# Steady attention tiles: a group of transposes ahead of the output projection, the gate behind the residual

## The chip, the core and the metric

One core of one Trainium2 chip runs the whole kernel in one launch. The metric is device time in microseconds, the median over the runs of a kernel. TensorE (PE, its weight loads PEld), VectorE (DVE), ScalarE (ACT), GpSimd (POOL) and SyncE (SP) each work through a queue of their own in program order and wait for one another through semaphores.

## What is computed

A block of two parts over x of 2 x 1024 rows by 256, all in float32: gated cross-attention to a context of 77 rows (16 heads of 16), then a gated mixture of 8 experts that takes one expert for each row.

```python
x = x + tanh(g_xattn) * xattn(layernorm(x), ctx)
x = x + tanh(g_ffn) * ffn(layernorm(x))

# xattn: Q, K, V, out are 256x256; scores / 4, causal (k > q is -inf), softmax over 77 keys
out = softmax(Q @ K.T / 4 + mask) @ V
return out.transpose(0, 2, 1, 3).reshape(B, Lq, 256) @ wo.T + bo

# ffn: top-1 of 8 experts, hidden width 1024
probs = softmax(xt @ Wr + br)
gates, idx = max(probs), argmax(probs)
h = relu(layer_norm(xt) @ W1[idx] + b1[idx])
y = (h @ W2[idx] + b2[idx]) * gates
```

## The kernel before

**Stages.** Setup (context, weights, keys and values) takes the first 30 us or so. Then a loop over 16 tiles of 128 rows does the attention, the second layer norm's statistics and the router, and writes every finished row with its gate to a scratch in DRAM. After that the rows are gathered by expert, in slots of 128, and the two expert layers run slot by slot until the end. The change lies in the loop over tiles alone.

**The loop is software-pipelined by hand.** Each engine has its own copy of the loop over n, and in iteration n it does parts of several tiles: the scores of tile n, the softmax's transposes and the attention product of tile n-1, the output projection, residual and row of tile n-2, the router and gate of tile n-3. There is no scheduler: the order of the calls in each engine's loop (POOL from line 472, ACT 659, DVE 1184, PE 1688) is the order in its queue.

**PE, iteration n (from 2 on).** `scores(n)` (line 1536), `transpose_O(n-2)` (1604, two transposes of the normalised product `On` into bank `pA`), `transpose_P(n-1, 0)` (1562, chunks 0 to 3 of the softmax `Pb` into bank T0), `project(n-2)` (1614, `OT` by `wo` into `pB`), `transpose_P(n-1, 1)` (chunks 4 to 7 into bank T1), `transpose_x(n+1)`, `transpose_P(n-1, 2)` (chunks 8 and 9 into T0), `attend(n-1)` chunks 0 to 7 (1588, into `pB`), `query(n+1)`, the last two chunks of `attend`, and `route(n)` (1625, the router's logits of x into T1). All transposes carry line 1509, where the helper stands. `project` waits for ACT's copy of the transposed `On`; the second group of transposes waits for both halves of the exponential and for `dve_xg`, the count of logits that DVE has read out of T1; `attend` waits for the copies of `Pb` and for the residual of the tile before, which reads the same bank `pB`.

**ACT, iteration n.** `copy_OT(n-2)` (614), `copy_PT(n-1, 0)` (602), `exp(n, 0)` (597, half of the heads), `copy_PT(n-1, 1)`, `copy_XX(n+1)`, `copy_PT(n-1, 2)`, `exp(n, 1)`, `query(n+1)`, then `z_row(n-3)` and `x2_row(n-2)` (633 and 625, the two halves of a row to be stored, into `pay`, three slots) and `gate_exp(n-3)`. `x2_row(i)` waits until the store of row i-3 has landed, since it takes the same slot of `pay`.

**DVE, iteration n.** Maximum and subtraction over half of the heads (`smax` 896, `ssub` 902), `resid(n-2)` (924, reads the projection from `pB`), the other half, `stats2(n-2)`, `stats1(n+3)`, `router(n-3)`, `norm(n-1)` (911, three instructions, the last of which at line 921 writes `On`), `normed1(n+2)`, `logits(n-2)`, `x_logits(n)` (937, reads T1), and at the very end `gate(n-3)` (973, two instructions, lines 976 and 980) for the tiles in `GATES_DVE`, which are 0 to 8. So the gates lie at the end of iterations 3 to 11, ahead of the first `smax` of iterations 4 to 12. The later tiles' gates are made by POOL.

**POOL, iteration n.** The roots for the two layer norms, `x_plus_bias(n+2)`, `store_row` (410, a store of 128 rows of 2080 bytes from `pay` to the scratch, line 416, after the gate and ACT's two halves of the row), and steps that turn the biases to bf16. Here `store_row(n-3)` runs for n from 3 to 11, none in iteration 12, and `store_row(n-4)` from 13 on.

Iteration 8 is the first of the second batch, where PE adds the mask to the scores (line 1557); iteration 13 holds the first ranks of the router (line 1636 on), and DVE begins with their table at its end. Below, "tile n" is iteration n of the loop.

Of the kernel before, what the change touches and what calls it, by code (L numbers as in the profile page):

```python
# [23 lines left out]
GATES_DVE = range(0, 9)  # L24
# [44 lines left out]
def flamingo(nc, x, ctx_in, mask, g_x, g_f, wq, bq, wk, bk, wv, bv, wo, bo,  # L69
# [5 lines left out]
    with ExitStack() as ctx:  # L75
# [103 lines left out]
        def cv(name):  # L179
            a, b_ = CONST_AT[name]  # L180
            return cst[:, a:b_]
# [188 lines left out]
        def _(e):  # L370
# [39 lines left out]
            def store_row(i):  # L410
                if i not in GATES_DVE:
                    gate(i)
                e.wait_ge(*gated(i))
                e.wait_ge(g["act_z"], i + 1)
                e.wait_ge(g["act_px2"], i + 1)
                e.dma_start(scratch[128 * i:128 * i + 128, :], pay[:, i % 3, :]).then_inc(rsem[i % 3], 16)
# [55 lines left out]
            for n in range(NT):  # L472
                if n >= 2:
                    rstd2(n - 2)
                if n == 0:
                    e.wait_ge(d["bo"], 16)
                    e.wait_ge(g["act_tg"], 1)
                    e.tensor_scalar(bob[:, :], bob[:, :], tg[:, 0:1], None, ALU.mult).then_inc(g["pool_bo"], 1)
                    rstd1(2)
                    e.wait_ge(g["pool_bo"], 1)  # L480
                    x_plus_bias(0)
                    x_plus_bias(1)
                    e.wait_ge(d["cst"], 16)
                    e.tensor_copy(iotab[:, :], cv("iota128")).then_inc(g["pool_iota"], 1)
                    e.memset(pay[:, :, 513:PW], 0.0).then_inc(g["pool_own"], 1)
                    t_pad = own.up()
                    e.wait_ge(d["up"], 16)
                    e.tensor_copy(upperb[:, :], upper).then_inc(g["pool_up"], 1)
                if n == 3:
                    for m in range(2):  # L490
                        e.wait_ge(g["act_KT"], m + 1)
                        e.tensor_tensor(Kbd[:, 1, m, :].rearrange("p (j k) -> p j k", j=2),
                                        KT[:, m, :].unsqueeze(1).broadcast_to([128, 2, LK]), pairs,
                                        ALU.mult).then_inc(g["pool_Kbd"], 1)
                if n + 3 < NT:
                    rstd1(n + 3)
                if n + 2 < NT:
                    x_plus_bias(n + 2)
                if n == 3:
                    e.wait_ge(g["pool_own"], t_pad)  # L500
                if 3 <= n < 12:
                    store_row(n - 3)
                elif n > 12:
                    store_row(n - 4)
                if 4 <= n < 13:
                    e.wait_ge(g["pool_xb"], min(n + 3, NT))
                    for nth in range(3 * n - 12, min(3 * n - 9, 25)):
                        bias_step(nth)
                    e.wait_ge(g["pool_b96"], min(3 * n - 9, 25))
# [64 lines left out]
        def _(e):  # L574
# [22 lines left out]
            def exp(i, m):  # L597
                p2 = Pb[i % 2][:, 616 * m:616 * m + 616]
                e.wait_ge(g["dve_Sm"], 2 * i + m + 1)
                e.activation(p2, p2, ACT.Exp, scale=0.25).then_inc(g["act_P"], 1)  # L600
# [58 lines left out]
            for n in range(NT):  # L659
                if n >= 2:  # L660
                    copy_OT(n - 2)
                if n:
                    copy_PT(n - 1, 0)
                exp(n, 0)
                if n == 0:
                    copy_XX(1)
                    exp(0, 1)
                    e.wait_ge(d["gg"], 32)
                    e.activation(tg[:, :], gx[:, :], ACT.Tanh).then_inc(g["act_tg"], 1)
                if n:  # L670
                    copy_PT(n - 1, 1)
                    if n + 1 < NT:
                        copy_XX(n + 1)
                    copy_PT(n - 1, 2)
                    exp(n, 1)
                if n + 1 < NT:
                    query(n + 1)
                if n >= 3:
                    z_row(n - 3)
                if n == 2:  # L680
                    e.wait_ge(g["dve_pois"], 1)
                if n >= 2:
                    x2_row(n - 2)
                if n >= 3:
                    gate_exp(n - 3)
                if n == 1:
                    e.wait_ge(g["pe_wT"], 4)
                    e.wait_ge(g["act_tg"], 1)
                    e.activation(wT["wo"][:, :, 0:D], bank["T1"].rearrange("p (k d) -> p k d", k=2), ACT.Copy,
                                 scale=tg[:, 0:1]).then_inc(g["act_wT"], 1)  # L690
                    e.wait_ge(g["pe_wT"], 5)
                    e.wait_ge(g["pe_lg"], 2)
                    e.activation(wT["wo"][:, :, D:DX], pA[:, 256:272].rearrange("p (k d) -> p k d", k=2), ACT.Copy,
                                 scale=tg[:, 0:1]).then_inc(g["act_wT"], 1)
                    e.activation(boR[:, :], pA[:, 272:280], ACT.Copy, scale=tg[:, 0:1]).then_inc(g["act_wT"], 1)
# [166 lines left out]
        def _(e):  # L862
# [321 lines left out]
            for n in range(NT):  # L1184
                t_max[0] = smax(n, 0)
                ssub(n, 0, t_max[0])
                if n >= 2:
                    resid(n - 2)
                t_max[1] = smax(n, 1)
                if n == 1:  # L1190
                    value_blocks()
                ssub(n, 1, t_max[1])
                if n >= 2:
                    stats2(n - 2)
                if n == 0:
                    e.wait_ge(g["pe_V"], 1)
                    e.wait_ge(g["pool_V"], 2)
                    for b in range(B):
                        e.tensor_scalar(
                            vnat[:, b, :, 0:16], pB[0:LK, 256 * b:256 * b + 256].rearrange("p (h d) -> p h d", h=H),  # L1200
                            vcol[0:LK, b:b + 1], None, ALU.mult).then_inc(g["dve_V"], 1)
                    stats1(2)
                if n == 1:
                    poison()
                if n == 3:
                    e.wait_ge(g["dve_pois"], 1)
                    mask_bias(1)
                if n + 3 < NT:
                    stats1(n + 3)
                if n >= 3:  # L1210
                    together(router(n - 3))
                if n:
                    norm(n - 1)
                if n + 2 < NT:
                    normed1(n + 2)
                if n == 0:
                    e.wait_ge(g["pe_ln"], 1)
                    e.tensor_copy(bcol[:, 4:10], pB[:, 0:6]).then_inc(g["dve_lnb"], 1)
                    for m in range(2):
                        e.tensor_tensor(wrc[:, m, :], wrs[:, m, :], pB[:, 128:136], ALU.subtract).then_inc(  # L1220
                            g["dve_wrc"], 1)
                if n >= 2:
                    logits(n - 2)
                if n == 1:
                    x_logits(0)
                if n:
                    x_logits(n)
                if n == NT - 3:
                    e.wait_ge(g["pe_xT"], NT - 1)
                    early, table = rank(0), first_table()  # L1230
                    next(early)
                    next(table)
                if n == NT - 2:
                    for _ in range(3):
                        next(early)
                if n - 3 in GATES_DVE:
                    gate(n - 3)

            r_of, is_new = {}, {}

# [260 lines left out]
        def _(e):  # L1501
# [186 lines left out]
            for n in range(NT):  # L1688
                scores(n)
                if n >= 2:  # L1690
                    transpose_O(n - 2)
                    transpose_P(n - 1, 0)
                    project(n - 2)
                if n == 1:
                    e.wait_ge(d["sel"], 32)
# [24 lines left out]
                if n == 1:  # L1720
                    warm(WARM[1], bank["T0"])
                    transpose_P(0, 0)
                if n:
                    transpose_P(n - 1, 1)
                    if n >= 2:
                        e.wait_ge(g["act_OT"], n - 1)
                    else:
                        e.wait_ge(g["act_Q"], 2 * n + 1)
                    if n + 1 < NT:
                        transpose_x(n + 1)  # L1730
                    transpose_P(n - 1, 2)
                    attend(n - 1, range(8 if n > 1 else NC))
# [310 lines left out]
```

## Time and profile before

| what | us |
|---|---|
| median of 3 runs (286.43 to 289.65) | 287.1 |
| the profiled execution | 286.55 |
| its span, from first to last instruction | 284.7 |
| tile 10 in it, from 92.22 to 99.63 | 7.41 |
| tile 14 in it, from 122.17 to 129.25 | 7.08 |

The profile is of one execution. A timeline row tells start, length, engine (PEld is PE's weight load, which overlaps its matmuls), line, operation and its operands' names, how many instructions are merged into the row (x4), and in brackets how long the engine sat idle ahead of it and what ended this. The ends of matmuls are modelled, so their starts are the better mark. In a row by stretches stand the stretch, its length, and for PE, PEld, DVE, ACT and POOL the busy time and the number of instructions, then the clock granted to PE (1.00 is all of it), the busy share of the DMA engines and their GB/s. A row of waits tells who waited, for whom, how long in all, how often and the longest.

### The profile page before, as it was taken

What the parts mean: (1) busy time and instruction counts of PE and PEld (TensorE: products, weight loads), DVE (VectorE), ACT (ScalarE), POOL (GpSimd) and SP (SyncE); (2) the same over time, 40 slices, a digit from 0 to 9 for tenths busy, and PEclk for the clock granted to TensorE, in tenths of its full rate; (3) what the DMA queues carried; (4) which work ended last, traced back from release to release, by engine and by line L of the source; (5) the groups of instructions that cost most, each with busy time, mean ns of one, the idle gap of its engine ahead of it and who ended that gap; (6) DMA issues with size and microseconds to landing.
All of it is one profiled execution on the core that took longest, in us unless ns stands there. A gap on an engine that the chain in (4) does not pass through costs nothing.

```text
span 284.7 us, 7387 instructions
## 1 busy us (share of the span) xinstructions
PE 273.6 (96%) x2382; PEld 238.5 (84%) x2382; DVE 208.6 (73%) x682; ACT 165.7 (58%) x444; POOL 137.5 (48%) x259
## 2 busy tenths in 40 slices
PE   5999999999999999999999999999999999999993
PEld 2768898889898888998779889999879789988992
DVE  3678489999999999988887986795554745534554
ACT  3333467777777777767567574786527545443551
POOL 3325245577777777544688622644302342222331
PEclk9799999999999999999999999999999999999999
DMA  6999995011101555455133221422112102210211
GB/s 188 311 307 372 374 383 190 39 40 39 40 37 41 186 187 185 151 187 185 69 96 102 94 79 59 128 62 63 58 41 59 54 22 81 75 58 21 60 56 59
DMA packets 19834, 34.44 MB, mean 121 GB/s; under 512 B 2534, under 2 KB 14628, under 8 KB 19785
## 3 DMA queue, kind: packets, MB, share of 16 engines
q1 hardware_dynamic: 15369, 21.26, 22.7%
q0 software_dynamic: 4128, 12.49, 13.6%
q8 instruction: 25, 0.41, 0.6%
q14 instruction: 24, 0.20, 0.2%
q10 hardware_dynamic: 288, 0.09, 0.1%
HBM read 27.47 MB, written 6.75 MB: 120 GB/s over the span
## 4 chain that ended last, share of the span: by engine, by line
PE 82%; DVE 8%; issue 3%; ACT 2%; DMA 2%; POOL 1%; ACTq 0%; DVEq 0%; POOLq 0%
PE pS L1825 19%; PE pB L1599 11%; PE pB L1895 10%; PE pT L1509 6%; PE pB L1619 6%; PE pB L1900 5%; PE pA L1509 4%; PE pS L1553 3%; PE pA L1532 3%; PE pT L1532 2%; DMA W2s<-in_L_xattn_bk_dram 2%; PE pT L1629 2%; DVE hA L1272 1%; PE pT L1850 1%; PE pT L1870 1%
## 5 line engine op out<-in xcount | busy, mean ns | idle before, releaser
L1825 PE MATMUL pS<-znf,W1c 128*128 128x128 f32 x576 | 71.3, 277 | 0.1
L1825 PEld LDWEIGHTS pS<-znf,W1c 128*128 128x128 f32 x576 | 67.1, 192 | 3.4 <-issue 2.8
L452 POOL DMA_INDIRECT out_dram<-yo,idxs x17 | 17.3, 1020 | 71.7 <-DVE yo L1303 67.2
L1599 PEld LDWEIGHTS pB<-VB,PT 128*128 128x128 f32 (+1 forms) x320 | 38.1, 192 | 3.0 <-issue 3.0
L1599 PE MATMUL pB<-VB,PT 128*128 128x51 f32 (+1 forms) x320 | 39.5, 272 | 0.8 <-DVE xs L928 0.3
L739 ACT ACTIVATE hA<-pS,b1s 128x128 f32<-128x128 f32 x72 | 20.5, 367 | 33.8 <-PE pS L1825 31.0
L1895 PE MATMUL pB<-W2p,hT 128*128 128x512 f32 x136 | 38.9, 408 | 0.2 <-DVE ticks L1312 0.2
L600 ACT ACTIVATE Pb<-Pb 128x616 f32<-128x616 f32 x32 | 22.9, 717 | 19.0 <-DVE Pb L906 19.0
L1272 DVE TENSOR_SCALAR hA<-pS,b1s 128x128 f32<-128x128 f32 x72 | 20.2, 343 | 18.6 <-PE pS L1825 18.6
L750 ACT ACTIVATE hT<-hA 128x512 fp32r<-128x512 f32 x36 | 23.2, 645 | 14.3 <-DVE hA L1272 14.2
L435 POOL DMA_INDIRECT zin<-rows_dram,idxg x21 | 23.2, 1105 | 11.5 <-issue 5.3
L906 DVE TENSOR_TENSOR Pb<-pS,mx 128x616 f32<-128x616 f32 x32 | 25.6, 799 | 3.0
L1895 PEld LDWEIGHTS pB<-W2p,hT 128*128 128x128 f32 x136 | 23.0, 189 | 4.9 <-issue 1.2
L898 DVE TENSOR_REDUCE mx<-pS 128x8 f32<-128x616 f32 x32 | 25.3, 790 | 0.9 <-PE pS L1557 0.9
L1279 DVE TENSOR_TENSOR hT<-hA,hT 128x512 fp32r<-128x512 f32 x36 | 24.3, 686 | 1.5 <-ACT hT L750 0.2
L1509 PE MATMUL pT<-cst,Pb 128*128 128x128 f32 (+1 forms) x160 | 24.9, 273 | 0.0
L1900 PEld LDWEIGHTS pB<-W2p,hT 128*128 128x128 f32 x136 | 20.7, 188 | 3.5 <-DVE hT L1279 0.5
L608 ACT ACTIVATE PT<-pT 128x512 f32<-128x512 f32 x32 | 18.8, 589 | 6.7 <-PE pT L1509 5.9
L1900 PE MATMUL pB<-W2p,hT 128*128 128x256 f32 x136 | 21.5, 280 | 0.0
L1509 PEld LDWEIGHTS pT<-cst,Pb 128*128 128x128 f32 (+1 forms) x160 | 19.0, 139 | 2.2 <-ACT PT L608 0.2
L1619 PE MATMUL pB<-woT,OT 128*128 128x264 f32 x64 | 18.5, 412 | 0.6
L389 POOL TENSOR_SCALAR mv<-mv 128x1 f32<-128x1 f32 x16 | 3.8, 235 | 29.8 <-DVE mv L935 29.7
(278 smaller groups left out, 533.6 us busy)
## 6 DMA issues: line engine op xcount, KB each, us to landing
W1s<-in_L_ffn_W_dram SPq DMA_DIRECT2D x8, 1024.0 KB, 10.7
W2s<-in_L_ffn_W_dram SPq DMA_DIRECT2D x8, 1024.0 KB, 11.3
rows_dram<-pay POOLq DMA_DIRECT2D x16, 260.0 KB, 3.0
xs<-in_x_dram SPq DMA_DIRECT2D x3, 512.0 KB, 6.1
W2s<-in_sel_dram SPq DMA_DIRECT2D x1, 385.0 KB
zin<-rows_dram,idxg POOLq DMA_INDIRECT x21, 3.7
out_dram<-yo,idxs POOLq DMA_INDIRECT x17, 2.5
W1s<-in_L_xattn_wk_dram SPq DMA_DIRECT2D x1, 256.0 KB, 4.7
```

What stands on the lines that cost most here:

```text
L435: e.indirect_dma_start(zin[s % NZ][:, :], None, scratch[0:128 * GA, :] if s < KA else scratch, bass.IndirectOffsetOnAxis(ap=idxg[:, s:s + ...
L750: e.activation(hT[s % 2][0][:, 512 * n:512 * n + 512], half_of(s, n)[:, :], ACT.Copy).then_inc(g["act_hT"], 1)
L898: e.tensor_reduce(mx[:, i % 2, 8 * m:8 * m + 8].rearrange("p (n h) -> p n h", n=2), heads(m), AX.X, ALU.max).then_inc(g["dve_own"], 1)
L906: e.tensor_tensor(Pb[i % 2][:, 616 * m:616 * m + 616].rearrange("p (n h k) -> p n h k", n=2, h=4), heads(m), mx[:, i % 2, 8 * m:8 * m + 8] ...
L1272: e.tensor_scalar(half_of(s, 1)[:, 128 * c:128 * c + 128], pS[:, 2 * (s % 2) + 1, 128 * c:128 * c + 128], b1s[:, 4 + c, s:s + 1], 0.0, ALU ...
L1279: e.tensor_tensor(lo, half_of(s, n)[:, :], hi, ALU.subtract).then_inc(g["dve_hT"], 1)
L1509: return e.transpose(o, i, ident[0:n, 0:n])
L1599: t = e.matmul(pB[:, 17 * h0:17 * h0 + 51], PT[i % 2][0:n, c, :], VB[0:n, b, c, :], start=(c == 0), stop=(c == NC - 1), skip_group_check=True)
L1619: t = e.matmul(pB[:, 0:DX], OT[:, k, :], wT["wo"][:, k, :], start=(k == 0), stop=(k == 1))
L1825: t = e.matmul(pS[:, 2 * (s % 2) + n, 128 * c:128 * c + 128], W1c[k][n][:, 128 * c:128 * c + 128], znf[s % 2][:, 128 * k:128 * k + 128], s ...
L1895: e.matmul(o2, hT[s % 2][0][:, 128 * c:128 * c + 128], W2p[c // 2][:, :, D * (c % 2):D * (c % 2) + D], start=False, stop=True, skip_group_ ...
L1900: t = e.matmul(o, hT[s % 2][1][:, 128 * c:128 * c + 128], W2p[c // 2][:, 0, D * (c % 2):D * (c % 2) + D], start=False, stop=True, skip_gro ...
```

## The change

In PE's queue the second group of transposes, `transpose_P(n-1, 1)`, goes from behind `project(n-2)` to ahead of it, for n from 2 on; in iteration 1 the order stays. In ACT's queue its copy, `copy_PT(n-1, 1)`, goes ahead of `exp(n, 0)`, likewise from 2 on. In DVE's queue the gate goes from the end of an iteration to behind the residual of the next one, so that it lies between `resid(n-2)` and the second `smax`. In POOL's queue `store_row(n-4)` runs in every iteration from 4 on, so rows 0 to 8 are stored an iteration later and the later ones when they were. No instruction is added or taken out.

```diff
--- before.py
+++ after.py
@@ -496,11 +496,9 @@
                     rstd1(n + 3)
                 if n + 2 < NT:
                     x_plus_bias(n + 2)
-                if n == 3:
+                if n == 4:
                     e.wait_ge(g["pool_own"], t_pad)
-                if 3 <= n < 12:
-                    store_row(n - 3)
-                elif n > 12:
+                if n >= 4:
                     store_row(n - 4)
                 if 4 <= n < 13:
                     e.wait_ge(g["pool_xb"], min(n + 3, NT))
@@ -661,14 +659,17 @@
                     copy_OT(n - 2)
                 if n:
                     copy_PT(n - 1, 0)
+                if n >= 2:
+                    copy_PT(n - 1, 1)
                 exp(n, 0)
                 if n == 0:
                     copy_XX(1)
                     exp(0, 1)
                     e.wait_ge(d["gg"], 32)
                     e.activation(tg[:, :], gx[:, :], ACT.Tanh).then_inc(g["act_tg"], 1)
+                if n == 1:
+                    copy_PT(0, 1)
                 if n:
-                    copy_PT(n - 1, 1)
                     if n + 1 < NT:
                         copy_XX(n + 1)
                     copy_PT(n - 1, 2)
@@ -1186,6 +1187,8 @@
                 ssub(n, 0, t_max[0])
                 if n >= 2:
                     resid(n - 2)
+                if n - 4 in GATES_DVE:
+                    gate(n - 4)
                 t_max[1] = smax(n, 1)
                 if n == 1:
                     value_blocks()
@@ -1233,8 +1236,6 @@
                 if n == NT - 2:
                     for _ in range(3):
                         next(early)
-                if n - 3 in GATES_DVE:
-                    gate(n - 3)
 
             r_of, is_new = {}, {}
 
@@ -1690,6 +1691,7 @@
                 if n >= 2:
                     transpose_O(n - 2)
                     transpose_P(n - 1, 0)
+                    transpose_P(n - 1, 1)
                     project(n - 2)
                 if n == 1:
                     e.wait_ge(d["sel"], 32)
@@ -1720,8 +1722,9 @@
                 if n == 1:
                     warm(WARM[1], bank["T0"])
                     transpose_P(0, 0)
+                if n == 1:
+                    transpose_P(0, 1)
                 if n:
-                    transpose_P(n - 1, 1)
                     if n >= 2:
                         e.wait_ge(g["act_OT"], n - 1)
                     else:
```

## Rows read from the trace of the kernel before

**Rows 1.** Busy time by stretches, tiles 10 and 14

```profile
92.22:99.63 7.41, 7.29 (x67) 6.46 (x66) 6.78 (x23) 5.30 (x15) 5.69 (x14) 1.00 0.51 179
...
122.17:129.25 7.08, 7.04 (x67) 6.45 (x66) 6.17 (x21) 4.69 (x13) 3.58 (x8) 1.00 0.52 189
```

**Rows 2.** Waits from 47 to 122 us, ten tiles

```profile
PEld pA L1509 <- DVE On L921: 2.3, 9, 0.8
...
DVE rden L915 <- PE pB L1599: 0.4, 1, 0.4
```

**Rows 3.** Timeline of DVE from one product On to the next, tile 10

```profile
92.49 0.42 DVE L921 TENSOR_TENSOR On<-pB,rden 128x256 f32<-128x256 f32 x1
...
93.29 0.22 DVE L943 SCALAR_TENSOR_TENSOR xs<-pT,sdx,boR 128x8 f32<-128x8 f32 x1
...
93.43 0.15 DVE L976 RECIPROCAL Lg<-Lg 128x1 f32<-128x1 f32 x1
...
93.82 0.79 DVE L898 TENSOR_REDUCE mx<-pS 128x8 f32<-128x616 f32 x1
...
95.43 0.42 DVE L928 TENSOR_TENSOR xs<-pB,xs 128x264 f32<-128x264 f32 x1
...
99.34 0.17 DVE L915 TENSOR_SCALAR rden<-pB 128x16 f32<-128x16 f32 x1
...
99.90 0.42 DVE L921 TENSOR_TENSOR On<-pB,rden 128x256 f32<-128x256 f32 x1
```

**Rows 4.** Timeline of PE and ACT in tile 10

```profile
93.25 0.60 PE L1509 MATMUL pT<-cst,Pb 128*128 128x128 f32 x4
...
93.45 0.38 ACT L618 ACTIVATE OT<-pA 128x256 f32<-128x256 f32 x1 [0.47 <-PE pA L1509]
...
93.88 0.74 PEld L1619 LDWEIGHTS pB<-woT,OT 128*128 128x128 f32 x4 [0.27 <-ACT OT L618]
...
93.88 1.16 PE L1619 MATMUL pB<-woT,OT 128*128 128x264 f32 x4
...
94.88 0.60 PE L1509 MATMUL pT<-cst,Pb 128*128 128x128 f32 x4
...
95.31 0.38 PE L1509 MATMUL pA<-cst,xh 128*128 128x128 f32 x2
...
95.55 0.72 ACT L600 ACTIVATE Pb<-Pb 128x616 f32<-128x616 f32 x1 [1.06 <-DVE Pb L906]
...
95.97 1.86 PEld L1599 LDWEIGHTS pB<-VB,PT 128*128 128x128 f32 x16 [0.31 <-issue]
```

**Rows 5.** Timeline, tile 2: project and residual

```profile
34.53 1.16 PE L1619 MATMUL pB<-woT,OT 128*128 128x264 f32 x4
...
35.72 0.43 DVE L928 TENSOR_TENSOR xs<-pB,xs 128x264 f32<-128x264 f32 x1 [0.62 <-PE pB L1619]
```

**Rows 6.** Timeline, tile 14: project, residual, attention product, normalisation

```profile
123.82 1.16 PE L1619 MATMUL pB<-woT,OT 128*128 128x264 f32 x4
...
125.01 0.43 DVE L928 TENSOR_TENSOR xs<-pB,xs 128x264 f32<-128x264 f32 x1
...
125.58 1.86 PEld L1599 LDWEIGHTS pB<-VB,PT 128*128 128x128 f32 x16
...
128.95 0.17 DVE L915 TENSOR_SCALAR rden<-pB 128x16 f32<-128x16 f32 x1 [0.44 <-PE pB L1599]
```

**Rows 7.** Timeline, tile 8: project and residual

```profile
79.37 1.16 PE L1619 MATMUL pB<-woT,OT 128*128 128x264 f32 x4
...
80.57 0.43 DVE L928 TENSOR_TENSOR xs<-pB,xs 128x264 f32<-128x264 f32 x1
```

**Rows 8.** Timeline: a row's store on POOL, a later row's write on ACT

```profile
102.24 0.65 POOL L416 DMA_DIRECT2D rows_dram<-pay  x1
...
107.12 0.49 ACT L629 ACTIVATE pay<-xs,pois 128x256 f32<-128x256 f32 x1
```

**Rows 9.** The stores of line 416: us from issue to landing

```profile
DMA to landing us min/median/max: 2.4/3.0/5.2
```

## The prediction, on record before the changed kernel ran

> **What bounds the kernel now.** I read the busy time of each engine by stretch first, one stretch to a tile, from the start of one tile's scores to the start of the next. Tile 10 takes 7.41 us: PE is busy 7.29 of them, DVE 6.78, ACT 5.30 [rows 1]. By that table PE looks like the bound. The waits say otherwise: from 47 to 122 us, ten tiles, the view lists one wait of DVE for another engine, 0.4 us, while PE waits for `On` of DVE nine times [rows 2]. Then the timeline of DVE through tile 10 [rows 3]: the product that writes `On` starts at 92.49 and the next one at 99.90, which is 7.41 later, the whole period. Every step between starts where the one before lets go; the distances to what the busy time counts are waits for DVE's own results. So in the tiles that hold a gate on DVE, tiles 4 to 12, DVE's queue in program order sets the period, and PE's idle pieces (0.27 ahead of the project, 0.31 ahead of the attention product [rows 4]) are waits that it can afford. The second of them ends with the residual: 95.43 and 0.42 make 95.85, and 0.12 later, at 95.97, the attention product's weights load.
>
> Tile 14 holds no gate and takes 7.08 [rows 1]. There DVE waits: the residual starts 1.19 after the project's first matmul, and the normalisation waits 0.44 for the attention product [rows 6]. That is the other loop: `On`, its transposes, ACT's copy, the project, the residual, the attention product, the normalisation. The question is what the change does to the two loops.
>
> **The change part by part.**
>
> The gate. Its two instructions take DVE's queue from 93.43 to 93.82, 0.39 [rows 3]. Taken from ahead of the first maximum, DVE is ready for the residual at 95.43 - 0.39 = 95.04. Put behind the residual, the same 0.39 lies ahead of the second maximum, and the rest up to the next `On` is 0.39 later. What is queued behind it: second maximum, second subtraction, statistics, router, normalisation, and for the normalisation waits PE's transpose of `On`. Alone this is a zero sum. Its waits (the exponential of the gate a tile back, the row's slot three rows back) ended a tile earlier: nothing.
>
> The transposes. In tile 10 the first group's transposes start at 93.25; four of them take 94.88 to 95.31, so 0.43, in the queue [rows 4]. The first group is through at 93.68, the second would be at 94.11, and the project's first matmul, today at 93.88 after its wait for ACT's copy, starts there: 0.23 later, taken as 0.24 with the change of operand. So 0.19 of the four transposes fills the gap and 0.24 does not. The bounds: 0 from below, if they fitted the 0.27 gap whole, and 0.43 from above, if nothing of them fitted. I take 0.24, since both starts are rows. Their own inputs are there: the second exponential is from the tile before, and the logits that free bank T1 end at 93.29 + 0.22 = 93.51 [rows 3], 0.17 ahead of 93.68. That is the one new wait that is near; 0.1 more on DVE would show in it.
>
> The Trainium skill, TensorE: Matmul & The Clock Gate, Part 4 (PE-mode transpose), gives about 275 ns for a transpose in a kernel's context. Taken as the spacing of transposes in a row, four would need an estimated 1.1 us and the project would come about 0.9 late; over thirteen tiles the sum would end near 299, where the rows give 290.5. The trace disagrees with it as a spacing: four are listed at 0.60 in all and are through in 0.43 [rows 4]. So it gets no share of the chances.
>
> The residual. Where DVE waited for the project, the residual started 1.19, 1.19 and 1.20 after the project's first matmul: tile 2 [rows 5], tile 14 [rows 6], tile 8 [rows 7]. After the change: 94.12 + 1.20 = 95.32. DVE is ready at 95.04, so it stands for 0.28 that it has not stood before, the place that the gate filled. From the end of `On` (92.49 + 0.42 = 92.91) to the residual it was 2.52 and becomes 2.41, a gain of 0.11. From the residual to the next `On` there is 0.39 more. A gated tile: -0.11 + 0.39 = +0.28, 7.69 for 7.41. Does the PE loop hide any of it? From residual to normalisation DVE takes 3.91 (95.43 to 99.34 [rows 3]); on PE it is 0.54 to the attention product, and 3.37 from there to the normalisation (125.58 to 128.95 [rows 6]), also 3.91. So there is nothing to hide 0.39 in: DVE's 4.30 decides.
>
> The tiles that differ. In tile 8, where the second batch's mask is added on PE, the residual already stands behind the project (79.37 to 80.57 [rows 7]) and the gate ahead of it is covered; afterwards both count: 0.24 + 0.39 = +0.63. Tiles 2, 3, 13 and 14 have no gate, but their project comes 0.24 later too. In tile 14 the residual goes from 125.01 to 125.25, ends at 125.68, and the attention product can load at 125.80, where it loaded at 125.58: +0.22, since PE no longer has the four transposes behind the project and that would have let it start earlier. I take 0.22 for each of the four. Tile 15's residual is behind DVE's rank work, so nothing there.
>
> The copy ahead of the exponential. ACT waits 1.06 for DVE before the first exponential [rows 4]. The copy takes this place: after the first copy, about 94.4 to 95.0, and the exponential's input is there at about 95.1. Its result is read a tile later. Cost nothing; the cover is a tile's length, and without it the 0.6 of a copy would stand on ACT.
>
> The stores. Sixteen issues of a row, as before, the first nine a tile later in POOL's order, with no gate to wait for any more. What comes nearer is the slot: a row's store at 102.24 must have landed when ACT writes the row three further, at 107.12 [rows 8]. Landing takes 2.4 to 5.2, median 3.0 [rows 9], so 102.24 + 5.2 = 107.44 would be 0.32 late at worst, and ACT's idle 0.47 ahead of the copy of `On` [rows 4] covers this. Cost nothing; each further 0.1 of landing beyond 5.6 would be 0.1 on the loop. SP's own queue waits for those rows written by ACT and moves with the tiles; its last load is issued in tile 15 and is not near its reader.
>
> The sum: eight gated tiles at 0.28 are 2.24, tile 8 0.63, four ungated ones 0.88, together +3.75. On the profiled execution's 286.55 (span 284.7) that is 290.3; on the median of the runs shown, 287.1, it is 290.85. I forecast **290.5**.
>
> **The rivals.**
>
> A, no change that shows: the transposes fit the gap whole (the lower bound). Then the project stays at 93.88, the residual comes at 95.08, and a gated tile is -0.35 + 0.39 = +0.04; eight of them 0.3, tile 8 0.39, the others nothing: +0.7, 287.3 to 287.8. For it: the gap is 0.27 and would be a fit for two transposes. Against it: four take 0.43. Every 0.1 of delay less is 1.3 less in the sum, so a result of 288 to 289 would be a delay of 0.05 to 0.1.
>
> B, faster: PE is the bound, and both gaps, 0.27 and 0.31, go in the nine gated tiles: -5.2, so 281.3. This decides if DVE's queue has slack that its rows hide. Against it: DVE's 7.41 from `On` to `On` without a wait, and no DVE instruction is taken out. [...]
>
> C, slower still: the new nearnesses bite. If the logits are 0.1 late for bank T1, or the row's landing under the weights' loads goes to 6.5 (0.9 late, less 0.47), it is 0.1 in thirteen tiles or 0.4 in three: +1.3, 291.8.
>
> **How the numbers follow.** The forecast 0.70, A 0.18, B 0.05, C 0.07. The forecast's own range is 289.3 to 291.6 (delay of 0.15 to 0.3, either base). The range reaches down into A: 287.6 to 291.7; outside it are B, the lower end of A and the upper part of C, under 0.2. About 1% is what a measurement of this kernel can tell from no change; that lies at 290.0. Of the forecast's 0.70 some 0.55 lies above this; with C, slower is 0.62; A and the rest of the forecast make same 0.33; faster is 0.05.
>
> **What would show it.** Right, in tile 10 of the profile after: DVE waits about 0.3 for the project ahead of the residual in each gated tile; PE's wait ahead of the project is gone and that ahead of the transpose of `On` is longer, about 0.5; the project's first matmul stands some 1.2 behind the end of `On`, where it stood 0.97; the gated period is 7.7. Wrong: a gated period of 7.4 with no wait of DVE (A), or of 6.8 to 7.0 (B); a wait of ACT for a row's landing, or of the second group's transposes for the logits (C).

## The result and the profile after

| kernel | median us | runs | against before, with its 95% interval |
|---|---|---|---|
| before | 287.55 | 4 | |
| changed | 290.94 | 4 | 1.0105 (1.0067 to 1.0142) |
| changed, measured again | 290.59 | 7 | 1.0092 (1.0056 to 1.0128) |

The third row, like the experiments below, is set against 28 to 30 runs of the kernel before taken beside it (here 30, median 287.96). The change makes the kernel slower by about 1%. The profiled execution's span is 288.5 us, where it was 284.7.

Tile 10 by stretch, from its scores to the next, columns as in [rows 1]:

```profile
94.45:102.05 7.60, 7.08 (x67) 6.41 (x66) 6.87 (x24) 5.20 (x15) 5.68 (x14) 1.00 0.47 174
```

The period is 7.60 for 7.41, and PE's busy time in it fell from 7.29 to 7.08. The timeline of the same tile, PE, its weight loads and DVE:

```profile
95.11 0.42 DVE L922 TENSOR_TENSOR On<-pB,rden 128x256 f32<-128x256 f32 x1
...
95.59 0.20 PEld L1510 LDWEIGHTS pA<-cst,On 128*128 128x128 f32 x2 [0.57 <-DVE On L922]
...
95.87 1.04 PE L1510 MATMUL pT<-cst,Pb 128*128 128x128 f32 x8
...
96.05 0.79 DVE L899 TENSOR_REDUCE mx<-pS 128x8 f32<-128x616 f32 x1
...
96.64 0.75 PEld L1620 LDWEIGHTS pB<-woT,OT 128*128 128x128 f32 x4
96.74 1.05 PE L1620 MATMUL pB<-woT,OT 128*128 128x264 f32 x4
96.94 0.80 DVE L907 TENSOR_TENSOR Pb<-pS,mx 128x616 f32<-128x616 f32 x1
...
97.83 0.43 DVE L929 TENSOR_TENSOR xs<-pB,xs 128x264 f32<-128x264 f32 x1
...
98.18 0.15 DVE L977 RECIPROCAL Lg<-Lg 128x1 f32<-128x1 f32 x1
98.38 1.86 PEld L1600 LDWEIGHTS pB<-VB,PT 128*128 128x128 f32 x16 [0.41 <-issue]
...
98.58 0.79 DVE L899 TENSOR_REDUCE mx<-pS 128x8 f32<-128x616 f32 x1
...
102.72 0.42 DVE L922 TENSOR_TENSOR On<-pB,rden 128x256 f32<-128x256 f32 x1
```

Against [rows 3, 4]: the eight transposes run through in one piece, the wait of 0.27 ahead of the project is gone, and the project's first matmul stands 1.21 behind the end of `On` (95.53 to 96.74), where it stood 0.97. In tile 10 of the kernel before, the residual starts 0.72 behind the subtraction that is queued ahead of it, 95.43 in [rows 3] and here:

```profile
94.71 0.80 DVE L906 TENSOR_TENSOR Pb<-pS,mx 128x616 f32<-128x616 f32 x1
```

By that distance DVE would have been at the residual at 97.66 in the changed kernel (96.94 + 0.72), and it starts it at 97.83. The gate then takes 0.40 of its queue, 98.18 to 98.58. From residual to the next `On` it is 4.89 for 4.47. What PE gained it gives back at the transpose of `On`: 0.57 of waiting, where the ten tiles of before showed 2.3 in nine waits [rows 2]. Two rows of the same view of after, 47 to 126 us:

```profile
PEld pA L1510 <- DVE On L922: 5.2, 9, 0.9
...
ACT pay L627 <- DMA rows_dram<-pay: 0.4, 1, 0.4
```

To compare many kernels I use one measure from here on: the distance from one start of `On` to the next, on DVE's timeline, and its sum over tiles 3 to 15. Tile 2 is left out; why is told in the last section.

| kernel | tile 3 | 4 | 6 | 7 | 8 | 10 | 12 | 13 | 14 | 15 | tiles 3 to 15 |
|---|---|---|---|---|---|---|---|---|---|---|---|
| before | 7.76 | 7.39 | 7.35 | 7.43 | 7.58 | 7.41 | 7.41 | 7.09 | 7.70 | 6.89 | 96.19 |
| changed | 7.90 | 7.55 | 7.69 | 7.61 | 7.70 | 7.61 | 7.61 | 7.21 | 7.81 | 6.87 | 98.32 |
| changed, again | 7.91 | 7.55 | 7.70 | 7.62 | 7.70 | 7.62 | 7.61 | 7.21 | 7.81 | 6.88 | 98.39 |
| transposes alone | 7.90 | 7.38 | 7.35 | 7.42 | 7.70 | 7.43 | 7.42 | 7.20 | 7.82 | 6.87 | 96.69 |
| gate and stores alone | 7.76 | 7.41 | 7.70 | 7.47 | 7.58 | 7.48 | 7.48 | 7.08 | 7.69 | 6.90 | 96.89 |
| stores alone | 7.77 | 7.36 | 7.35 | 7.44 | 7.57 | 7.42 | 7.42 | 7.09 | 7.69 | 6.89 | 96.20 |
| short gate, as before | 7.76 | 7.12 | 7.09 | 7.09 | 7.58 | 7.09 | 7.10 | 7.09 | 7.69 | 7.13 | 94.02 |
| short gate, changed | 7.90 | 7.30 | 7.28 | 7.29 | 7.70 | 7.28 | 7.44 | 7.22 | 7.82 | 7.13 | 96.21 |
| product on POOL | 7.76 | 7.12 | 7.09 | 7.10 | 7.58 | 7.10 | 7.09 | 7.09 | 7.70 | 7.12 | 94.01 |
| product on POOL, turns | 7.76 | 7.09 | 7.09 | 7.09 | 7.59 | 7.09 | 7.09 | 7.09 | 7.70 | 6.95 | 93.80 |

So the change costs 2.13 to 2.20 in these tiles. That is less than the profiles' spans say: of their 3.8 apart, 1.19 lies ahead of the first of these products (29.47 and 30.66), where the change touches nothing.

### The profile page after: what moved, and what is told of

The parts are those of the page before. It is cut to its first block, busy times and chain, and to the rows that moved or that the text cites. A ratio compares the mean times of both kernels' runs of the same rounds, so it can differ in the third digit from the quotient of the medians.

```text
span 288.5 us, 7387 instructions
## 1 busy us (share of the span) xinstructions
PE 272.3 (94%) x2382; PEld 238.5 (83%) x2382; DVE 209.3 (73%) x682; ACT 165.1 (57%) x444; POOL 137.7 (48%) x259
## 4 chain that ended last, share of the span: by engine, by line
PE 67%; DVE 22%; issue 4%; ACT 2%; DMA 2%; ACTq 0%; DVEq 0%; POOL 0%; SPq 0%; POOLq 0%
PE pS L1828 19%; PE pB L1898 10%; PE pT L1510 6%; PE pB L1903 5%; PE pB L1600 5%; PE pB L1620 4%; PE pA L1510 4%; DVE Pb L907 3%; DVE mx L899 3%; DVE xs L929 2%; DMA W1s<-in_L_xattn_wk_dram 2%; DVE On L922 2%; PE pS L1554 1%; PE pA L1533 1%; DVE st L934 1%
## 5 line engine op out<-in xcount | busy, mean ns | idle before, releaser
L1510 PE MATMUL pT<-cst,Pb 128*128 128x128 f32 (+1 forms) x160 | 22.8, 273 | 0.0
L606 ACT ACTIVATE PT<-pT 128x512 f32<-128x512 f32 x32 | 17.6, 595 | 6.4 <-PE pT L1510 5.6
L1510 PEld LDWEIGHTS pT<-cst,Pb 128*128 128x128 f32 (+1 forms) x160 | 18.0, 139 | 0.9 <-ACT PT L606 0.2
L1620 PE MATMUL pB<-woT,OT 128*128 128x264 f32 x64 | 17.1, 390 | 0.1
```

Source lines behind the costliest of these rows:

```text
L1510: return e.transpose(o, i, ident[0:n, 0:n])
L1620: t = e.matmul(pB[:, 0:DX], OT[:, k, :], wT["wo"][:, k, :], start=(k == 0), stop=(k == 1))
```

## The experiments

The theory (T): two loops share each tile. One is DVE's queue in program order. The other runs from `On` through its transposes, ACT's copy, the project and the residual to the attention product and the normalisation. The gate ahead of the first maximum stood in the first loop just where the second needed its time. The rivals: the later project costs by itself (A), the gate's new place costs by itself (G), the stores or the setup (S), and PE's gaps were the bound (B).

**The changed kernel again.** No edit.

> The changed kernel once more, for its time and a second profile. The loop is measured here from the product On of tile 2 to that of tile 16: 106.94 us before, 109.18 in the first profile after, so +2.24; the other 1.2 of the span's growth lies ahead of tile 2, where the change touches nothing. Theory T (two loops: DVE's queue in order, and On, transposes, copy, project, residual, attention product; the gate used to cover DVE's wait for the project): +2.2 in the loop again, gated period 7.61, and the offset ahead of tile 2 is another one, so about 1.008 in time. Rival S (the rows stored a tile later, or what lies ahead of the loop, is part of the change): the offset of 1.2 comes back, 1.012.

Measured 1.0092 (1.0056 to 1.0128); tiles 3 to 15 at 98.39, the gated period 7.62. The first product `On` starts at 31.76 here. The interval holds both 1.008 and 1.012, so the time does not part T from S; the tiles agree with T, and that the start lies elsewhere from profile to profile, in kernels with and without the change, is told in the last section.

**The transposes alone.**

```diff
 # the changed kernel, with gate and stores where they were
+                if 3 <= n < 12:
+                    store_row(n - 3)
+                elif n > 12:
                     store_row(n - 4)
-                if n - 4 in GATES_DVE:
-                    gate(n - 4)
...
+                if n - 3 in GATES_DVE:
+                    gate(n - 3)
```

> Only the transposes ahead of the project and their copy ahead of the exponential; gate and stores as before. T: the project comes 0.24 later, but DVE reaches the residual after its gate at 2.52 behind the end of On anyway and the project is through at 2.30, so the gated period stays at 7.41; the four tiles without a gate lose 0.12 each as in the changed kernel, tile 8 about 0.1: loop +0.6, ratio 1.002. Rival A (what costs is the later project, whatever lies beside it): +0.2 in every tile, loop +2.2, ratio 1.008. Rival B (PE's gap was the bound): gated period 7.1, loop -2.5.

Measured 1.0021 (0.9993 to 1.0049), tiles 3 to 15 +0.50. The gated tiles from 7 on stand at 7.42 to 7.43. Its timeline in such a tile:

```profile
94.01 0.42 DVE L924 TENSOR_TENSOR On<-pB,rden 128x256 f32<-128x256 f32 x1
...
94.94 0.16 DVE L979 RECIPROCAL Lg<-Lg 128x1 f32<-128x1 f32 x1
...
95.64 1.06 PE L1622 MATMUL pB<-woT,OT 128*128 128x264 f32 x4
...
96.23 0.80 DVE L909 TENSOR_TENSOR Pb<-pS,mx 128x616 f32<-128x616 f32 x1
...
96.95 0.42 DVE L931 TENSOR_TENSOR xs<-pB,xs 128x264 f32<-128x264 f32 x1
```

The project is as late as in the changed kernel, 1.21 behind the end of `On`. But the residual follows the subtraction by 0.72 as before, without a wait, since the gate lies ahead and DVE arrives only now. A falls, and so does B: PE's gap ahead of the project is closed and the tile is as long as it was.

**The gate and the stores alone.**

```diff
 # the kernel before
                 if n >= 2:
                     resid(n - 2)
+                if n - 4 in GATES_DVE:
+                    gate(n - 4)
...
-                if n - 3 in GATES_DVE:
-                    gate(n - 3)
 # and the stores as in the change
```

> Only the gate behind the residual and the rows stored a tile later; transposes and copies as before. T: the residual now waits for the project, 2.17 behind the end of On for 2.52, and 0.41 of gate lies behind it: gated period 7.47, the tiles without a gate unchanged, tile 8 +0.1: loop +0.6, ratio 1.002. Rival G (the gate behind the residual costs its whole 0.4, since it delays the second maximum): gated period 7.8, loop +3.5, ratio 1.012. Rival S (the stores): ACT waits for a row's landing in several tiles.

Measured 1.0029 (1.0004 to 1.0054), tiles 3 to 15 +0.70, the gated period 7.47 to 7.48 from tile 7 on. Its timeline:

```profile
94.76 0.42 DVE L919 TENSOR_TENSOR On<-pB,rden 128x256 f32<-128x256 f32 x1
...
95.24 0.20 PEld L1507 LDWEIGHTS pA<-cst,On 128*128 128x128 f32 x2 [0.55 <-DVE On L919]
...
96.15 0.74 PEld L1617 LDWEIGHTS pB<-woT,OT 128*128 128x128 f32 x4 [0.27 <-ACT OT L616]
96.16 1.16 PE L1617 MATMUL pB<-woT,OT 128*128 128x264 f32 x4
...
96.59 0.80 DVE L904 TENSOR_TENSOR Pb<-pS,mx 128x616 f32<-128x616 f32 x1
...
97.35 0.43 DVE L926 TENSOR_TENSOR xs<-pB,xs 128x264 f32<-128x264 f32 x1
```

The residual stands 0.04 behind where DVE could have been (96.59 + 0.72 = 97.31) and 1.19 behind the project. From the end of `On` it is 2.17, as in tile 13, which has no gate, for 2.52 before; the 0.4 of gate behind it takes all of that gain back and 0.06 more. G's 0.4 a tile is not there. Of the +0.70, tile 6 has 0.35, more than T has for it; it comes up again below. Tile 8, forecast at +0.1, did not move.

The two parts cost 0.50 and 0.70 alone, and 2.13 to 2.20 together. In a gated tile it is 0.01, 0.06 and 0.20.

**The stores alone.**

```diff
 # the kernel before, with
+                if n >= 4:
                     store_row(n - 4)
```

> Only the rows stored a tile later; gate, transposes and copies as before. T: nothing, gated period 7.41, loop 106.9, ratio 1.000; ACT waits for a row's landing no more than 0.6 in all. Rival S: the landing comes too near to ACT's write of the row three further, a wait of 0.3 or more in several tiles, loop +0.5 to +1.5.

Measured 0.9986 (0.9961 to 1.0011), tiles 3 to 15 at 96.20 for 96.19. ACT waited twice for a row's landing, 0.7 in all for the 0.6 allowed, late in the loop (from 137 us on); it is 0.7 in the kernel before too, and with gate and stores moved. S falls as far as the stores go. This kernel's first `On` starts at 29.59.

**A short gate, as before and in the changed kernel.**

```diff
-                e.reciprocal(L3[:, 4:5], L3[:, 1:2]).then_inc(g["dve_own"], 1)
                 if i >= 3:
                     e.wait_ge(rsem[i % 3], 16 * (i // 3))
-                e.wait_ge(g["dve_own"], own.up())
-                e.tensor_scalar(pay[:, i % 3, 512:513], L3[:, 4:5], tg[:, 1:2], None, ALU.mult).then_inc(
-                    g["dve_gate"], 1)
+                e.reciprocal(pay[:, i % 3, 512:513], L3[:, 1:2]).then_inc(g["dve_gate"], 1)
```

> The kernel before with one instruction of DVE less in each gate: the reciprocal goes straight into the row, and the product with tanh(g_ffn) is left out in tiles 0 to 8, so those rows' second part comes out unscaled. From tile 3 to tile 15 the loop took 96.2 us before. T (DVE's queue is the bound of the gated tiles): the second instruction and its wait take 0.26 of the queue (0.19 in tiles 4 to 6), the gated period goes from 7.41 to 7.15, tile 8 stays, since the mask on PE covers its gate: loop -1.9, ratio 0.9935. Rival B (PE is the bound of the tile): no change, 7.41, ratio 1.000.

> The changed kernel with the same instruction of each gate left out, so the same rows come out unscaled. T: the gate behind the residual is all on the loop there, tile 8 too, so 0.26 in six tiles and 0.19 in three: -2.1 against the changed kernel, gated period 7.35; that is the time of the kernel before within 0.3, ratio 1.001. Rival A (the later project costs 0.2 a tile by itself): it stays 2 us above the kernel before, 1.007.

Measured 0.9942 (0.9919 to 0.9964) on the kernel before, and 1.0019 (0.9992 to 1.0045) on the changed one, both against the kernel before. In tiles 3 to 15 that is -2.17, and for the changed kernel -2.1 to -2.2 against itself. One instruction of 128 x 1 fewer on DVE in nine tiles is worth 0.6% of the kernel: DVE's queue was the bound there, and B falls a second time. The step was a little larger than I had put it. The two instructions hold 0.39 of the queue [rows 3] (0.31 to 0.32 in tiles 4 to 6, whose rows find their slot unused and have no store to wait for), and the one that is left holds 0.06 to 0.07, as here in the changed kernel:

```profile
95.97 0.43 DVE L929 TENSOR_TENSOR xs<-pB,xs 128x264 f32<-128x264 f32 x1
96.33 0.15 DVE L979 RECIPROCAL pay<-Lg 128x1 f32<-128x1 f32 x1
96.39 0.78 DVE L899 TENSOR_REDUCE mx<-pS 128x8 f32<-128x616 f32 x1
```

So it is 0.32 and not 0.26 (0.25 and not 0.19 in tiles 4 to 6); the wait of the second instruction for the first's result is part of it. The tiles' periods in the table fell by about that. On the kernel before, tile 8 did not gain, as expected, and the other gated tiles came down to 7.08 to 7.12, which is the period of tile 13, where there is no gate. On the changed kernel they came to 7.28 to 7.30 for the 7.35 expected, but tile 8 stayed at 7.70 where 0.26 was expected of it: a miss, taken up with tile 8 below. Tile 15 of both took 0.24 to 0.26 longer (7.13), which is under what is left open.

Tile 12 of the changed kernel with the short gate took 7.44. There the stores did cost something: ACT waited 0.84 for a row's landing ahead of its write into the slot, so its copy of `On` came late, and with it the project:

```profile
110.69 0.43 DVE L929 TENSOR_TENSOR xs<-pB,xs 128x264 f32<-128x264 f32 x1 [0.26 <-PE pB L1617]
```

It is the one gated tile of the changed order in which the copy was again what the project had to wait for (it ended at 109.44), and the first load and the first matmul started together, at 109.50. The residual followed 1.19 behind them; in the tiles around it the matmul came 0.10 to 0.11 behind the load and the residual 1.09 to 1.10 behind the matmul.

**The product on POOL; and turns on DVE.**

```diff
 # DVE's gate(i) keeps the reciprocal alone; POOL's store_row(i), for the tiles of GATES_DVE:
+                    e.wait_ge(g["dve_gate"], i + 1)
+                    if i >= 3:
+                        e.wait_ge(rsem[i % 3], 16 * (i // 3))
+                    e.tensor_scalar(pay[:, i % 3, 512:513], Lg[:, i % 3, 2, 4:5], tg[:, 1:2], None, ALU.mult).then_inc(
+                        g["pool_gate"], 1)
 # and in the second run, on DVE, from n = 4 on:
-                stats2(n - 2) ... stats1(n + 3) ... together(router(n - 3))
+                together(stats_in_turn(2, n - 2), stats_in_turn(1, n + 3), router(n - 3))
```

> The kernel before with the gate's product given to POOL, ahead of the row's store, where POOL has about 1 us of idle time in a tile; DVE keeps the reciprocal. All rows as in the reference. T: as with the product left out, gated period 7.15, loop -1.9, ratio 0.9935, as long as POOL's 0.35 and its wait keep its roots ahead of DVE's logits. Rival P (POOL becomes the bound): DVE waits for POOL's root ahead of the logits, no gain or a loss, 1.000 to 1.005. Rival B: 1.000.

> As the run with the product on POOL, and from tile 4 on the two statistics and the router take turns on DVE, so that the waits of one for its own result are filled by the others. All rows as in the reference. T: DVE's queue falls below the other loop, so the gated tiles take what tiles without a gate take, 7.1: loop -2.5, ratio 0.991, and DVE waits for the project and the attention product there as in tile 13. If DVE's waits for itself are not the cost (rival D: the time is in the instructions alone), it stays at 7.15, 0.9935.

Measured 0.9933 (0.9906 to 0.9961) and 0.9908 (0.9874 to 0.9942). POOL has the time for it and P falls, as DVE is not listed waiting for POOL's roots; the first run's POOL in a tile:

```profile
94.17 0.30 POOL L417 TENSOR_SCALAR pay<-Lg,tg 128x1 f32<-128x1 f32 x1
...
94.77 0.66 POOL L422 DMA_DIRECT2D rows_dram<-pay  x1 [0.30 <-POOL pay L417]
```

In the second run DVE at last waits in the middle of a gated tile, for the attention product (line 1622 in that kernel), ahead of the normalisation:

```profile
98.37 0.22 DVE L992 TENSOR_SCALAR Lg<-Lg 128x8 f32<-128x8 f32 x1
98.90 0.17 DVE L921 TENSOR_SCALAR rden<-pB 128x16 f32<-128x16 f32 x1 [0.30 <-PE pB L1622]
```

The tile stays at 7.09: the other loop is now the bound, with 0.30 to spare on DVE. Since the first run was at 7.09 to 7.12 already, the second gains 0.21 in tiles 3 to 15, most of it in tile 15 (0.17), and the two intervals overlap. That the turns pay is not shown by the time; that DVE's waits for its own results were time of its queue is (rival D falls by the gap of 0.30 that appears). Both versions beat the kernel before and the changed one.

## Why the prediction came out, step by step

**Direction and reason: right.** The bound was read from a wait list with almost no entry for DVE, not from the busy time, and the runs above bear it out: less on DVE moves the gated tiles by what is taken, down to the 7.09 that the other loop sets, and less waiting on PE does not move them. The Trainium skill (Perfetto Trace Analysis, "Identifying the Most-Contended Engine") takes the engine with the highest occupancy for the most contended, but for TensorE it has one go by the busy share of the weight loads and not by that of the matmuls. In tile 10 the weight loads are busy 6.46 us, the matmuls 7.29 and DVE 6.78 [rows 1]: the matmuls alone would point at PE, the rule as it stands points at DVE, and the runs agree with it.

**The project's delay: right.** Forecast 0.24 later, 1.21 behind the end of `On`; measured 1.21. The eight transposes stand 0.11 apart (95.87 to 96.74). The Trainium skill (TensorE: Matmul & The Clock Gate, Part 4) gives about 275 ns for one transpose, there of bf16, in a kernel's context. As the length of one, as the profile lists it, the trace agrees: eight are listed at 1.04 and start 0.11 apart, which leaves about 0.27 for the last. As a spacing it does not.

**The residual behind the project: the term that was too big.** The prediction took 1.20 from the project's first matmul to the residual, from three tiles of before. Measured it is 1.09 in nearly every tile of the changed kernel. So this is the term of the sum that was mis-sized: 1.20 for 1.09 in each tile whose residual waits. The three tiles [rows 5, 6, 7] had in common what the change takes away: the project waited there for ACT's copy with its first weight load, so load and first matmul started together (93.88 both in [rows 4]). In the changed kernel the copy is done before the transposes are, the first load starts at 96.64 behind them and the matmul at 96.74. Counted from the load it is 1.19 to 1.20 in both, and in the one tile of the changed order where the copy was late again (tile 12 with the short gate) it was 1.19 from the matmul too. DVE therefore stood 0.17 and not 0.28, and a gated tile came to +0.16 to +0.20 for +0.28 (tile 6, with a wait of another kind, to +0.34), a tile without a gate to +0.11 to +0.14 for +0.22.

**Tile 8: wrong.** Forecast +0.63, measured +0.12. Of the two terms the transposes' 0.24 came, less the 0.11 above; the gate's 0.39 did not. The residual of tile 7 in the kernel before, with tile 8's project at 79.37 [rows 7], and then the same stretch of the changed kernel:

```profile
73.01 0.42 DVE L928 TENSOR_TENSOR xs<-pB,xs 128x264 f32<-128x264 f32 x1
```

```profile
74.92 0.43 DVE L929 TENSOR_TENSOR xs<-pB,xs 128x264 f32<-128x264 f32 x1
...
79.81 0.42 DVE L922 TENSOR_TENSOR On<-pB,rden 128x256 f32<-128x256 f32 x1
...
81.53 1.06 PE L1620 MATMUL pB<-woT,OT 128*128 128x264 f32 x4
...
82.62 0.43 DVE L929 TENSOR_TENSOR xs<-pB,xs 128x264 f32<-128x264 f32 x1 [0.19 <-PE pB L1620]
```

From the residual to the next tile's project it is 6.36 before and 6.61 in the changed kernel. In that stretch PE goes through the attention product, the query, the scores, the mask and the transposes, and in tile 8 no wait for `On` is listed. The gate behind tile 7's residual makes `On` 0.4 later; in other gated tiles PE then waits 0.57 for it, and here the mask takes that time. So the project comes 1.30 behind the end of `On`, only 0.09 later than in a tile without the mask, where it came 0.49 later before. The gate's 0.39 is covered by PE's queue in its new place as it was in its old one: tile 8 takes 7.57 to 7.59 in every kernel with the old order of transposes and 7.70 in every kernel with the new one, wherever the gate lies and however short it is. I had named the longer wait for `On` as a sign and not used it as slack, and made the same mistake again with the short gate.

**The sum.** Forecast +3.75 in the loop; tiles 2 to 15 gave +2.24: 1.66 for 2.24 in the eight gated tiles, 0.12 for 0.63 in tile 8, 0.48 for 0.88 in the four without a gate, -0.02 in tile 15. The time, 290.94 against the forecast's 290.5, agrees better than its terms do, and that is luck: the profile of after started its tiles 1.19 later for another reason, and +2.24 on the forecast's base of 287.1 would have been 289.3, the lower end of the forecast's own range. By the ratios the change costs 2.6 to 3.0 us; the loop's 2.2 lies in their intervals.

**The rest.** The copy ahead of the exponential: nothing, as said (the transposes alone leave the gated tiles where they were). The stores: nothing, shown by the stores alone; in the changed kernel ACT waited for a landing once between 47 and 126 us, 0.4, and twice behind that, and no gated tile shows it. Once it did cost 0.16, in tile 12 of the changed kernel with the short gate. The prediction's price for this was reckoned unevenly: by its rows a landing may take 4.88 and 0.47, so 5.35 and not 5.6, and one of 6.5 would be 1.62 late and not 0.9. Rival A falls: the project came the whole 0.24 later. Its scale of 1.3 us for each 0.1 would, with the 0.11 above, have brought the sum to 2.3, but by two misses that cancel, a gated tile at 0.17 for 0.21 and tile 8 at 0.52 for 0.12. The signs named ahead held but for two sizes: DVE's wait was to be 0.3 and is 0.17 (too short for the list of waits), the gated period 7.7 and is 7.61.

**Left open.** In tile 6 of the three profiles with the whole gate behind the residual (7.69, 7.70, 7.70; 7.35 before) the first subtraction starts 0.45 late, with the maximum it needs long done. With the gate and stores alone:

```profile
65.48 0.79 DVE L896 TENSOR_REDUCE mx<-pS 128x8 f32<-128x616 f32 x1
66.72 0.80 DVE L904 TENSOR_TENSOR Pb<-pS,mx 128x616 f32<-128x616 f32 x1 [0.45 <-DVE mx L896]
```

The same wait is not tied to that place. In the changed kernel with the short gate it is gone from tile 6, and it stands in tile 15 of all four kernels with one gate instruction less on DVE, of which three leave the gate at its old place; here in the changed kernel with the short gate:

```profile
132.75 0.80 DVE L907 TENSOR_TENSOR Pb<-pS,mx 128x616 f32<-128x616 f32 x1 [0.46 <-DVE mx L899]
```

In the two profiles of the changed kernel the view names PE's transposes as what ended it, but by the code the subtraction waits for those of two tiles back only. The cause is not shown, and no run was made for it; it is about 0.15 of the change's 2.2.

## What to carry to other kernels

When two engines are both nine tenths busy, ask which of them waits. In this loop the one whose queue ran from result to result without waiting for another engine set the period, even with the lower busy time, and closing the other's gap only moved it. Ask it tile by tile: where the mask kept PE busy, PE set the period and nothing done to DVE counted. A small instruction that seems to be in the way may stand in time that its queue would otherwise wait; before moving it, ask what the place behind it will wait for. And a distance taken from rows where the start waited holds only for starts that wait: count from the instruction that was held, here the weight load, not from the one behind it.

## What the runs showed that was not expected

The start of the tiles moves by up to 2.3 us from one profile to the next, in kernels that are the same up to there: the first `On` starts at 29.47 in the kernel before, 29.55 and 29.59 with gate or stores moved, 30.62 with the transposes, 30.66 and 31.76 in the two profiles of the changed kernel. Between the first two profiles the difference begins with the first weights' arrival; PE's first transposes of them, before and after:

```profile
5.92 0.65 PE L1509 MATMUL pT<-cst,W1s 128*128 128x128 f32 x4 [1.54 <-DMA W1s<-in_L_xattn_wk_dram]
```

```profile
6.67 1.11 PE L1510 MATMUL pT<-cst,W1s 128*128 128x128 f32 x4 [2.21 <-DMA W1s<-in_L_xattn_wk_dram]
```

They come 0.75 later and then run slower, 1.11 for 0.65. Tile 2 has a second such step. It takes 10.75 to 10.87 in seven of ten profiles and 12.03 to 12.42 in the others, among them the stores alone and the changed kernel's second. The stretch around it, in the kernel before and in that second profile of the changed one:

```profile
28.00:42.80 14.80, 14.29 (x135) 13.05 (x135) 9.76 (x29) 8.11 (x19) 5.14 (x13) 1.00 1.07 378
```

```profile
28.00:44.00 16.00, 15.80 (x138) 14.77 (x140) 9.71 (x32) 9.41 (x23) 3.57 (x10) 0.89 1.07 376
```

The clock granted to PE is 0.89 of full in the mean there, that is, part of the stretch at the lower of its two levels, 1.2 of 2.4 GHz, though PE is listed busy nearly all the time from 28 us up to it; the scores of tile 2 are listed at 1.22 us where the next tile's are at 0.81. These steps, 1.2 to 1.6 us, are half and more of what this change costs, which is why the tiles were compared one by one.
